# Causal attention in a two-layer kernel: the lower triangle is zeroed after the exponential by GpSimd instead of masked by matmuls before it

## The chip, the cores and the metric

One core of a Trainium2 chip runs the whole program. The metric is the device time of one execution in microseconds (us). The engines are TensorE (PE in the rows, PEld for its weight loads), VectorE (DVE), ScalarE (ACT), GpSimd (POOL) and SyncE (SP, which here issues most DMAs). Each runs its own list of instructions in order; they meet through semaphores.

## The reference, cut to what matters

```python
def _L0_attn_ref(x, Wqkv, bqkv, Wo, bo):        # x: 2 x 1024 x 512, 16 heads of 32
    kqv = (x @ Wqkv + bqkv).reshape(b, s, 3, NUM_HEADS, HEAD_SIZE)
    q, k, v = kqv[:, :, 0], kqv[:, :, 1], kqv[:, :, 2]
    scores = jnp.einsum('bsnh,btnh->bnst', k, q) / math.sqrt(HEAD_SIZE)
    ones = jnp.ones_like(scores)
    scores = jnp.triu(scores) + -10000.0 * jnp.tril(ones, k=-1)
    attn = jax.nn.softmax(scores, axis=2)
    out = jnp.einsum('bnkq,bknh->bqnh', attn, v)
    return out.reshape(b, s, -1) @ Wo + bo

x = L0_attn_x
xn = _layernorm(x)
x = x + attention(xn) + moe(xn)                  # 64 experts, 8 for each token, at most 256 tokens each
xn = _layernorm(x)
x = x + mamba(xn) + ternary_ffn(xn)
```

The softmax is causal: of each query only the keys up to its own position count. The router of the mixture of experts gives every token 8 slots in a table; the table says which token's row an expert gathers.

## The kernel before

The program runs phases one after the other, with a barrier of all engines between them: front (layer norm, projections, routing), attention, experts, combine, the input side of the Mamba layer, and scan with the ternary feed-forward layer. The change lies in the attention phase alone (`attention_phase`, and `attention_background`, which runs beside it).

**Turns.** Attention works in 8 turns: 4 groups of 4 heads (`HPG`) times 2 batches. `turns` runs the first six in a loop and the last two written out. A turn has 12 steps (`STEPS`): steps 0 to 3 are half 0 of the queries (columns 0 to 511) with key blocks 0 to 3, steps 4 to 11 are half 1 with key blocks 0 to 7. A key block has 128 keys. In 8 of the 12 steps (0 to 3 and 8 to 11) the key block meets the diagonal; there only the columns from the diagonal on are computed, so their widths are 512, 384, 256 and 128 (`width`). Steps 4 to 7 are 512 wide and lie above the diagonal.

**One step.** The transposed scores (keys on partitions, queries on columns) of the 4 heads come in two pairs: `scoresT(b, turn, n, pair)`, line 667, writes `st_ps` for two heads. On a diagonal step a second matmul (line 677) of the identity with `maskT` adds -2^127 to the block's lower triangle, where the key comes after the query. ScalarE then takes the exponential of the pair into `probs` (line 753), which has two buffers, by the step's parity. `values` (line 680) multiplies the probabilities by `v` into `o_ps` (which = 0) and by ones into `r_ps` (which = 1), eight matmul records each; `values(n, 0)` waits until both exponentials of step n are done. TensorE's order in step n is: scores pair 0 of step n, `values(n-1, 0)`, scores pair 1 of step n, `values(n-1, 1)`.

**The maxima of the next turn.** In all turns but the last, TensorE also computes the untransposed scores of the next turn in steps 4 to 9 (`piece`, line 650, 8 per step, with its own mask matmul at line 658, which stays), and VectorE takes their row maxima (line 780). The negated maxima are an additional row of `q`, so that the transposed scores come out with the maximum already taken off.

**VectorE besides.** After the maxima it makes one eighth of the ternary weights (`ternary`, lines 868 and 873), then the reciprocal of the sums (line 800) and the product (line 803). SyncE loads the next `q`, `k`, `v`, stores the output and the ternary weights.

**GpSimd.** It has no compute in this phase. Its whole list is `beside["scatter"]`: a load of the token numbers, then 128 indirect DMAs in a row (line 835), each of which writes one column of token numbers (128 of them) into the table, and a wait for all. The expert phase reads the table after the barrier.

Of the kernel before, what the change touches and what calls it, by code (L numbers as in the profile page):

```python
# [4 lines left out]
P = 128  # L5
# [3 lines left out]
NT = T // P  # L9
CH = 512  # L10
# [3 lines left out]
HPG = P // HD  # L14
NG = H // HPG
E, F, K, CAP = 64, 256, 8, 256
# [3 lines left out]
F32, F32R, BF16 = mybir.dt.float32, mybir.dt.float32r, mybir.dt.bfloat16  # L20
# [525 lines left out]
def attention_phase(nc, consts, qk_parts, v_rows, attnT, background):  # L546
# [5 lines left out]
    with ExitStack() as ctx:  # L552
# [8 lines left out]
        mask, maskT = sb("mask", [P, P], BF16), sb("maskT", [P, P], BF16)  # L561
# [15 lines left out]
             "pv_done", "taken", "recip_done", "out_done"))  # L577
        beside = background(ctx, sem)
# [70 lines left out]
        def _(pe):  # L649
# [17 lines left out]
            def scoresT(b, turn, n, pair):  # L667
                half, kb = STEPS[n]
                first, w = width(n)
                pe.wait_ge(probs_done, turn * NSTEPS * PAIRS + PAIRS * n + pair + 1)  # L670
                diagonal = P * kb == first
                for h in range(2):
                    i = 2 * pair + h
                    mm = nc.tensor.matmul(st_ps[:, pair, h, 0:w], k[0:QROWS + 1, b, i, P * kb:P * (kb + 1)],
                                          q[0:QROWS + 1, b, i, first:first + w], start=True, stop=not diagonal)
                    if diagonal:
                        mm = nc.tensor.matmul(st_ps[:, pair, h, 0:P], ident_b[:, :], maskT[:, :], start=False, stop=True)  # L677
                mm.then_inc(scoresT_ready, 1)

            def values(b, turn, n, which):  # L680

                half, kb = STEPS[n]
                first, w = width(n)
                if which == 0:
                    pe.wait_ge(probs_done, turn * NSTEPS * PAIRS + PAIRS * (n + 1) + 2)
                if kb == 0:
                    pe.wait_ge(taken, turn * 4 + 2 * half + which + 1)
                for i in range(HPG):
                    c = slice(HD * i, HD * (i + 1))
                    mm = nc.tensor.matmul((o_ps, r_ps)[which][c, first - CH * half:CH],  # L690
                                          v[:, b, kb, c] if which == 0 else ones[:, :],
                                          probs[:, n % 2, i, 0:w], start=(kb == 0), stop=(first + P == CH * (half + 1)))
                mm.then_inc(pv_done, 1)
# [27 lines left out]
            pe.wait_ge(consts_loaded, 64)  # L721
# [9 lines left out]
        def _(act):  # L731
# [3 lines left out]
            act.dma_start(maskT[:, :], consts["maskT"]).then_inc(consts_loaded, 16)  # L735
# [74 lines left out]
        @block.gpsimd  # L810
        def _(pool):
            beside["scatter"](pool)
# [4 lines left out]
def attention_background(nc, consts, table, slot_of, ffn_wT, scales, tern_d):  # L817


    def prepare(ctx, sem):  # L820
# [5 lines left out]
        tokens_loaded, scattered, below_done, tern_done = (  # L826
            sem(f"back_{n}") for n in ("tokens_loaded", "scattered", "below_done", "tern_done"))
        w_loaded, tern_stored = ([sem(f"back_{n}{b}") for b in range(2)] for n in ("w_loaded", "tern_stored"))

        def scatter(pool):  # L830
            pool.dma_start(tokens[:, :], consts["tokens"]).then_inc(tokens_loaded, 16)
            pool.wait_ge(tokens_loaded, 16)
            for t in range(NT):
                for k in range(K):
                    pool.indirect_dma_start(table, bass.IndirectOffsetOnAxis(ap=slot_of[:, t, k:k + 1], axis=0),
                                            tokens[:, t:t + 1], None).then_inc(scattered, 16)
            pool.wait_ge(scattered, 16 * NT * K)
# [37 lines left out]
        return {"scatter": scatter, "load": load, "store": store, "finish": finish, "start": start, "ternary": ternary}  # L875
# [1323 lines left out]
```

## Time and profile before

| quantity | value |
|---|---|
| runs of the kernel before | 3032.46, 3037.42, 3057.61 us; median 3037.42 us |
| profiled execution | 3032.84 us, its span 3031.0 us, mean granted TensorE clock 0.891 of full |
| busy over the span | PE 78%, DVE 71%, ACT 40%, POOL 57% |
| attention phase | from about 240 us to about 704 us; the transposed scores run from 289.9 us to 694 us |
| one middle turn | about 52 us; the last turn about 38 us |

The page gives shares of the whole span; phases with unlike limits are averaged in them. What decides here is read from the attention phase: from the timeline of TensorE and ScalarE in a middle turn and in the last one, from the groups of instructions between 290 and 700 us, and from the rows of GpSimd. A row of the timeline gives start, length, engine, line, operation, tiles, shapes and the number of instructions merged; in brackets stands how long the engine had been idle and what released it. "issue" is time in which the engine waited for nothing that the profile shows.

### The profile page before, as it was taken

What the parts mean: (1) busy time and instruction counts of PE and PEld (TensorE: products, weight loads), DVE (VectorE), ACT (ScalarE), POOL (GpSimd) and SP (SyncE); (2) the same over time, 40 slices, a digit from 0 to 9 for tenths busy, and PEclk for the clock granted to TensorE, in tenths of its full rate; (3) what the DMA queues carried; (4) which work ended last, traced back from release to release, by engine and by line L of the source; (5) the groups of instructions that cost most, each with busy time, mean ns of one, the idle gap of its engine ahead of it and who ended that gap; (6) DMA issues with size and microseconds to landing.
All of it is one profiled execution on the core that took longest, in us unless ns stands there. A gap on an engine that the chain in (4) does not pass through costs nothing. (4 is left out here: it accounts for less than half of the span.)

```text
span 3031.0 us, 39810 instructions
## 1 busy us (share of the span) xinstructions
PE 2353.8 (78%) x13163; PEld 1605.7 (53%) x13163; DVE 2157.1 (71%) x2686; ACT 1219.4 (40%) x1946; POOL 1721.4 (57%) x953
## 2 busy tenths in 40 slices
PE   6985999995999999995658777217867776785886
PEld 5763444444888898882226555105524543552553
DVE  5475777763665666654564776359999999999998
ACT  2110444343545555541223555325544444553443
POOL 0005730003777777767730444448887887887886
PEclk9985999997999999997778888559978997997998
DMA  6625446354888888868953232389877886986772
GB/s 249 238 108 131 99 112 180 97 146 161 259 268 267 262 270 268 264 216 277 325 191 124 114 128 88 129 207 243 219 190 208 218 217 169 231 226 169 230 199 73
DMA packets 312386, 588.83 MB, mean 194 GB/s; under 512 B 32129, under 2 KB 131729, under 8 KB 307138
## 3 DMA queue, kind: packets, MB, share of 16 engines
q1 hardware_dynamic: 281730, 516.57, 56.7%
q0 software_dynamic: 24672, 67.27, 7.9%
q10 hardware_dynamic: 5856, 3.41, 0.5%
q8 instruction: 64, 1.05, 0.2%
q14 instruction: 64, 0.52, 0.1%
HBM read 460.79 MB, written 126.22 MB: 194 GB/s over the span
## 5 line engine op out<-in xcount | busy, mean ns | idle before, releaser
L1929 POOL TENSOR_TENSOR scan_inp<-scan_ub,scan_bc 128x2048 f32<-128x2048 f32 x128 | 583.8, 4561 | 203.4 <-DVE scan_kept L2041 155.3
L1907 ACT ACTIVATE scan_decay<-scan_dtb,scan_a 128x512 f32<-128x512 f32 x512 | 351.9, 688 | 250.8 <-DVE scan_state L2041 190.1
L1961 PE MATMUL scan_ug_ps<-scan_xc,scan_tern_ug 128*128 128x256 f32 x2048 | 299.6, 303 | 133.7 <-DVE scan_h L2062 130.9
L1961 PEld LDWEIGHTS scan_ug_ps<-scan_xc,scan_tern_ug 128*128 128x128 f32 x2048 | 275.0, 206 | 200.9 <-issue 199.9
L992 POOL TENSOR_TENSOR moe_gu_lo<-moe_gu_in,moe_gu_hi 128x2048 fp32r<-128x2048 f32 x64 | 296.0, 4625 | 72.6 <-ACT moe_gu_hi L1073 72.0
L753 ACT ACTIVATE att_probs<-att_st_ps 128x1024 f32<-128x1024 f32 (+1 forms) x192 | 154.8, 810 | 302.7 <-PE att_st_ps L677 206.9
L2053 DVE TENSOR_TENSOR scan_out<-scan_state,scan_bc 128x512 f32<-128x512 f32 x384 | 258.0, 672 | 13.3 <-PE scan_y_ps L1990 12.1
L2041 DVE TENSOR_TENSOR_SCAN scan_state<-scan_decay,scan_inp 128x512 f32<-128x512 f32 x192 | 230.0, 1220 | 31.3 <-POOL scan_inp L1929 20.5
L2041 DVE TENSOR_TENSOR_SCAN scan_state<-scan_decay,scan_carry,scan_inp 128x512 f32<-128x512 f32 x192 | 241.7, 1281 | 8.9 <-ACT scan_decay L1907 5.6
L982 POOL COPY moe_index<-moe_tokens_of 128x2 uint32 (+1 forms) x64 | 72.3, 1130 | 305.7 <-DVE moe_tokens_of L1101 304.6
L780 DVE TENSOR_REDUCE att_top<-att_s_ps 128x1 f32<-128x512 f32 (+3 forms) x256 | 148.0, 590 | 121.1 <-PE att_s_ps L658 65.3
L1121 DVE TENSOR_TENSOR moe_h<-moe_act_g,moe_gu_ps 128x512 f32<-128x512 f32 x64 | 44.0, 688 | 224.2 <-PE moe_gu_ps L1029 217.1
L1586 POOL TENSOR_TENSOR min_fix<-min_ex,min_fix 128x1024 f32<-128x1024 f32 x16 | 45.4, 2860 | 259.3 <-DVE min_fix L1643 259.3
L1990 PE MATMUL scan_y_ps<-scan_out,scan_sel 128*32 128x512 f32 x1024 | 152.6, 671 | 32.5 <-POOL scan_out L1936 32.5
L655 PE MATMUL att_s_ps<-att_k,att_q 96*128 96x512 f32 (+3 forms) x384 | 149.3, 444 | 33.4 <-DMA att_k<-qk_parts 21.8
L1210 POOL DMA_INDIRECT comb_yg<-y_rows,row_of x128 | 136.2, 1064 | 60.1 <-issue 37.5
L1029 PE MATMUL moe_gu_ps<-moe_xt_lo,moe_gu_hi 128*128 128x256 f32 x1024 | 170.2, 289 | 0.0
L1936 POOL TENSOR_TENSOR scan_out<-scan_kept,scan_bc 128x512 f32<-128x512 f32 x128 | 163.8, 1280 | 10.7 <-DVE scan_kept L2041 10.7
L986 POOL DMA_INDIRECT moe_xg<-xn_rows,moe_index x128 | 124.4, 972 | 72.3 <-POOL moe_index L982 50.9
L1029 PE MATMUL moe_gu_ps<-moe_xt_hi,moe_gu_hi 128*128 128x256 f32 x1024 | 165.2, 284 | 0.0
L1029 PE MATMUL moe_gu_ps<-moe_xt_hi,moe_gu_lo 128*128 128x256 f32 x1024 | 165.1, 284 | 0.0
L1432 PE MATMUL min_acc<-min_xc,in_hi 128*128 128x512 f32 x512 | 143.5, 413 | 16.6 <-DMA min_xc<-xnT_lo 16.6
(232 smaller groups left out, 5557.4 us busy)
## 6 DMA issues: line engine op xcount, KB each, us to landing
scan_tern_ug<-tern SPq DMA_DIRECT2D x128, 512.0 KB, 8.0
moe_gu_in<-in_w_gate SPq DMA_DIRECT2D x64, 512.0 KB
moe_gu_in<-in_w_up SPq DMA_DIRECT2D x64, 512.0 KB
moe_d_in<-in_w_down SPq DMA_DIRECT2D x64, 512.0 KB, 3.4
y_rows<-moe_y SPq DMA_DIRECT2D x64, 512.0 KB, 4.7
scan_dtb<-m_dt SPq DMA_DIRECT2D x128, 256.0 KB, 6.1
scan_ub<-m_u SPq DMA_DIRECT2D x128, 256.0 KB, 9.3
scan_tern_down<-tern SPq DMA_DIRECT2D x128, 256.0 KB, 6.5
```

Of the source, the lines that this page charges most:

```text
L655: mm = nc.tensor.matmul(s_ps[:, u % 2, 0:e - a], q[0:QROWS, b, i, P * j:P * (j + 1)], k[0:QROWS, b, i, a:e], start=True, stop=not diagonal)
L753: nc.scalar.activation(probs[:, n % 2, 2 * pair:2 * pair + 2, 0:w], st_ps[:, pair, :, 0:w], ACT.Exp, scale=SCALE).then_inc(probs_done, 1)
L780: nc.vector.reduce_max(dst, s_ps[:, u % 2, 0:e - a], AX_X).then_inc(top_taken, 1)
L992: nc.gpsimd.tensor_tensor(gu_lo[:, b], gu_in[:, b], f32(gu_hi[:, b]), ALU.subtract).then_inc(gu_lo_done, 1)
L1029: mm = nc.tensor.matmul(gu_ps[:, b, w, f, :], (gu_hi, gu_lo)[wa][:, b, w, k, P * f:P * (f + 1)], (xt_hi, xt_lo)[xa][:, b, k, :], start=(q ...
L1907: nc.scalar.activation(decay[:, Q % 2], dtb[:, d % 2, j], ACT.Exp, scale=a_sb[:, CG * d + j, g:g + 1]).then_inc(decay_done, 1)
L1929: nc.gpsimd.tensor_tensor(inp[:, k % 2], ub[:, d % 2], bc[:, (n * SG + g) % BCS, 0, :].unsqueeze(1).broadcast_to([P, CG, CH]), ALU.mult).t ...
L1936: nc.gpsimd.tensor_tensor(out[:, Q % OUTS], state_of(Q), bc[:, (n * SG + g) % BCS, 1, :], ALU.mult).then_inc(pool_out_done, 1)
L1961: mm = nc.tensor.matmul(ug_ps[:, which], tern_ug[:, F % 4, which, P * k:P * (k + 1)], xc[:, part, k, SUB * sub:SUB * (sub + 1)], start=(k ...
L1990: nc.tensor.matmul(y_ps[CPS * j:CPS * (j + 1), :], sel[:, :], out[:, (CG * k + j) % OUTS, :], start=False, stop=(g == SG - 1)).then_inc(ou ...
L2041: nc.vector.tensor_tensor_scan(state_of(Q), decay[:, Q % 2], inp[:, Q // CG % 2, Q % CG], carry[:, q:q + 1] if n % 2 else 0.0, ALU.mult, A ...
L2053: nc.vector.tensor_tensor(out[:, Q % OUTS], state_of(Q), bc[:, (n * SG + g) % BCS, 1, :], ALU.mult).then_inc(out_done, 1)
```

## The change

The transposed scores get no mask matmul any more, on diagonal steps either. The exponential is taken of the unmasked block, so the lower triangle of the first 128 columns of `probs` holds numbers that don't belong there. After both exponentials of a diagonal step, GpSimd runs one `affine_select` over these 128 columns of the 4 heads (128 partitions x 512 elements, in place): it keeps an element where its column is at least its partition's number, and writes 0 elsewhere. It then signals `zeroed`, on which `values(n, 0)` waits in addition. `maskT` and its load go. The 128 scatters no longer run in a row from the start of the phase: two of them follow each of the 64 selects on GpSimd's queue, and the wait for all stands at the end. `sem_inc(part_begun)` is one semaphore instruction ahead of each two; nobody waits for it.

```diff
@@ attention_phase
-        mask, maskT = sb("mask", [P, P], BF16), sb("maskT", [P, P], BF16)
+        mask = sb("mask", [P, P], BF16)
+        zeroed = sem("zeroed")
+        DIAGONALS = [n for n, (half, kb) in enumerate(STEPS) if P * kb >= CH * half]
@@ scoresT (TensorE)
-                diagonal = P * kb == first
                 for h in range(2):
                     i = 2 * pair + h
                     mm = nc.tensor.matmul(st_ps[:, pair, h, 0:w], k[0:QROWS + 1, b, i, P * kb:P * (kb + 1)],
-                                          q[0:QROWS + 1, b, i, first:first + w], start=True, stop=not diagonal)
-                    if diagonal:
-                        mm = nc.tensor.matmul(st_ps[:, pair, h, 0:P], ident_b[:, :], maskT[:, :], start=False, stop=True)
+                                          q[0:QROWS + 1, b, i, first:first + w], start=True, stop=True)
@@ values (TensorE)
                 if which == 0:
                     pe.wait_ge(probs_done, turn * NSTEPS * PAIRS + PAIRS * (n + 1) + 2)
+                    if n in DIAGONALS:
+                        pe.wait_ge(zeroed, turn * len(DIAGONALS) + DIAGONALS.index(n) + 1)
@@ start of the phase
-            pe.wait_ge(consts_loaded, 64)
+            pe.wait_ge(consts_loaded, 48)
-            act.dma_start(maskT[:, :], consts["maskT"]).then_inc(consts_loaded, 16)
@@ GpSimd
-            beside["scatter"](pool)
+            beside["ready"](pool)
+            for turn in range(2 * NG):
+                for n in DIAGONALS:
+                    pool.wait_ge(probs_done, turn * NSTEPS * PAIRS + PAIRS * (n + 1) + 2)
+                    here = probs[:, n % 2, :, 0:P]
+                    nc.gpsimd.affine_select(here, here, [[0, HPG], [1, P]], ALU.is_ge, 0.0, base=0,
+                                            channel_multiplier=-1).then_inc(zeroed, 1)
+                    beside["scatter"](pool, turn * len(DIAGONALS) + DIAGONALS.index(n), 2 * NG * len(DIAGONALS))
+            beside["scattered"](pool)
@@ attention_background
-        def scatter(pool):
+        def ready(pool):
             pool.dma_start(tokens[:, :], consts["tokens"]).then_inc(tokens_loaded, 16)
             pool.wait_ge(tokens_loaded, 16)
-            for t in range(NT):
-                for k in range(K):
-                    pool.indirect_dma_start(table, bass.IndirectOffsetOnAxis(ap=slot_of[:, t, k:k + 1], axis=0),
-                                            tokens[:, t:t + 1], None).then_inc(scattered, 16)
+        def scatter(pool, part, parts):
+            pool.sem_inc(part_begun, 1)
+            for n in range(part * NT * K // parts, (part + 1) * NT * K // parts):
+                t, k = divmod(n, K)
+                pool.indirect_dma_start(table, bass.IndirectOffsetOnAxis(ap=slot_of[:, t, k:k + 1], axis=0),
+                                        tokens[:, t:t + 1], None).then_inc(scattered, 16)
+        def scattered_all(pool):
             pool.wait_ge(scattered, 16 * NT * K)
```

## Rows read from the trace of the kernel before

**Rows 1.** The page: its first line.

```profile
span 3031.0 us, 39810 instructions
```

**Rows 2.** Windows view: two attention turns of unlike kind; the first row names the columns.

```profile
core 0: us, PE busy (x) PEld busy (x) DVE busy (x) ACT busy (x) POOL busy (x), PEclk, DMA share, GB/s
...
500.00:552.00 52.00, 50.32 (x352) 23.55 (x352) 37.95 (x59) 21.40 (x28) 0.00 (x0) 1.00 0.54 141
...
657.00:700.00 43.00, 37.00 (x308) 14.90 (x300) 21.07 (x13) 22.89 (x32) 0.00 (x0) 0.98 0.28 86
```

**Rows 3.** Groups of instructions in the attention phase: the mask matmuls of the transposed scores.

```profile
L677 PE MATMUL att_st_ps<-att_maskT,att_ident_b 128*128 128x128 bf16 x256 | 58.6, 235 | 0.0
```

**Rows 4.** Timeline, TensorE, one middle turn: start, length, line, tiles; value matmuls of steps.

```profile
505.40 1.07 PE L690 MATMUL att_o_ps<-att_probs,att_v 128*32 128x512 f32 x8 [0.17 <-ACT att_probs L753]
...
514.19 0.43 PE L690 MATMUL att_o_ps<-att_probs,att_v 128*32 128x128 f32 x8
...
552.33 0.64 PE L690 MATMUL att_o_ps<-att_probs,att_v 128*32 128x256 f32 x8
...
553.96 0.42 PE L690 MATMUL att_o_ps<-att_probs,att_v 128*32 128x128 f32 x8
```

**Rows 5.** Timeline, ScalarE, same turn: the exponentials of steps 0, 1, 10 and 11.

```profile
503.33 2.83 ACT L753 ACTIVATE att_probs<-att_st_ps 128x1024 f32<-128x1024 f32 x3
507.25 0.81 ACT L753 ACTIVATE att_probs<-att_st_ps 128x768 f32<-128x768 f32 x1 [1.09 <-PE att_st_ps L677]
...
551.14 0.60 ACT L753 ACTIVATE att_probs<-att_st_ps 128x512 f32<-128x512 f32 x1 [0.84 <-PE att_st_ps L677]
...
553.53 0.38 ACT L753 ACTIVATE att_probs<-att_st_ps 128x256 f32<-128x256 f32 x1 [0.63 <-PE att_st_ps L677]
```

**Rows 6.** Timeline, TensorE, last turn: score pairs without and with mask, value matmuls.

```profile
680.73 0.73 PE L674 MATMUL att_st_ps<-att_q,att_k 97*128 97x512 f32 x2
681.40 1.06 PE L690 MATMUL att_r_ps<-att_probs,att_ones 128*32 128x512 f32 x8
...
684.25 0.50 PE L674 MATMUL att_st_ps<-att_q,att_k 97*128 97x512 f32 x1
...
685.11 1.06 PE L690 MATMUL att_r_ps<-att_probs,att_ones 128*32 128x512 f32 x8
...
686.85 1.06 PE L690 MATMUL att_o_ps<-att_probs,att_v 128*32 128x512 f32 x8
...
694.57 0.43 PE L690 MATMUL att_o_ps<-att_probs,att_v 128*32 128x128 f32 x8
```

**Rows 7.** Timeline: scatters on GpSimd beside VectorE's ternary work, and free of it.

```profile
343.80 3.67 DVE L873 SCALAR_TENSOR_TENSOR back_tern<-back_w,scales,back_below 128x1024 f32<-128x1024 f32 x3
...
344.36 1.56 POOL L835 DMA_INDIRECT table<-back_tokens,slot_of  x1 [0.31 <-issue]
...
347.48 0.95 POOL L835 DMA_INDIRECT table<-back_tokens,slot_of  x1 [0.30 <-issue]
```

**Rows 8.** Groups of GpSimd over the whole kernel, shapes apart: the prices at hand.

```profile
L1936 POOL TENSOR_TENSOR scan_out<-scan_kept,scan_bc 128x512 f32<-128x512 f32 x128 | 163.8, 1280 | 10.7 <-DVE scan_kept L2041 10.7
...
L982 POOL COPY moe_index<-moe_tokens_of 128x2 uint32<-128x2 uint32 x4 | 0.8, 192 | 305.7 <-DVE moe_tokens_of L1101 304.6 <-PE moe_xt_ps L1015 1.1
...
L175 POOL MEMSET front_zero_row<- 1x512 f32 x1 | 0.5, 514 | 0.0
```

**Rows 9.** Timeline of the expert phase: GpSimd and VectorE operations in each other's way.

```profile
1002.46 4.62 POOL L992 TENSOR_TENSOR moe_gu_lo<-moe_gu_in,moe_gu_hi 128x2048 fp32r<-128x2048 f32 x1 [2.06 <-ACT moe_gu_hi L1073]
...
1005.18 2.99 DVE L1123 TENSOR_TENSOR moe_d_lo<-moe_d_in,moe_d_hi 128x1024 fp32r<-128x1024 f32 x1
...
1007.04 1.17 POOL L982 COPY moe_index<-moe_tokens_of 128x2 uint32 x1
```

**Rows 10.** Windows view in the scan phase, same columns as in rows 2.

```profile
2138.00:2146.00 8.00, 3.31 (x20) 2.64 (x20) 7.93 (x13) 3.25 (x9) 6.82 (x4) 0.96 1.06 202
2146.00:2153.00 7.00, 6.84 (x27) 4.30 (x28) 6.71 (x10) 2.88 (x8) 5.01 (x5) 0.56 0.99 305
```

More of the change, by code:

```diff
@@ L825, in prepare @@
         below = sb("below", [P, 3, EIGHTH], F32)
-        tokens_loaded, scattered, below_done, tern_done = (
-            sem(f"back_{n}") for n in ("tokens_loaded", "scattered", "below_done", "tern_done"))
+        tokens_loaded, scattered, part_begun, below_done, tern_done = (
+            sem(f"back_{n}") for n in ("tokens_loaded", "scattered", "part_begun", "below_done", "tern_done"))
         w_loaded, tern_stored = ([sem(f"back_{n}{b}") for b in range(2)] for n in ("w_loaded", "tern_stored"))
-        def scatter(pool):
+        def ready(pool):
             pool.dma_start(tokens[:, :], consts["tokens"]).then_inc(tokens_loaded, 16)
             pool.wait_ge(tokens_loaded, 16)
-            for t in range(NT):
-                for k in range(K):
-                    pool.indirect_dma_start(table, bass.IndirectOffsetOnAxis(ap=slot_of[:, t, k:k + 1], axis=0),
-                                            tokens[:, t:t + 1], None).then_inc(scattered, 16)
+        def scatter(pool, part, parts):
[5 more added lines that the diff above has]
+        def scattered_all(pool):
             pool.wait_ge(scattered, 16 * NT * K)
@@ L874, in ternary @@
                                                ALU.is_gt, ALU.subtract).then_inc(tern_done, 1)
-        return {"scatter": scatter, "load": load, "store": store, "finish": finish, "start": start, "ternary": ternary}
+        return {"ready": ready, "scatter": scatter, "scattered": scattered_all, "load": load, "store": store, "finish": finish, "start": start, "ternary": ternary}
     return prepare
```

## Prediction

> **What bounds the kernel now.** I read the page's first line for the base [rows 1], then the attention phase alone, since nothing else is touched. The windows view says which engine sets the pace there: in a middle turn TensorE is busy 50.3 of 52 us, VectorE 38.0, ScalarE 21.4, GpSimd 0; in the last turn, which has no maxima to make, TensorE is busy 37.0 of 43 us (that window also holds the turn's idle end) [rows 2]. So a microsecond taken from TensorE's list is a microsecond gained, and one in which TensorE waits is lost. Then I read TensorE's and ScalarE's timelines of one turn for the place where the new wait is put: between the second exponential of a step and the value matmuls of that step. In step 0 ScalarE's three merged exponentials of 2.83 us begin at 503.33; the third of them is the 0.81 us one of step 1 (as the next row has it), so the second exponential of step 0 ends at about 505.35, and the value matmuls begin at 505.40 [rows 4, 5]. In step 11 the exponential ends at 553.53 + 0.38 = 553.91 and the value matmuls begin at 553.96 [rows 4, 5]. There is no slack at these two places: 0.05 us is the bare hand-over. In step 10 it is 552.33 - 551.74 = 0.59 us [rows 4, 5].
>
> **What goes.** 256 mask matmuls, 235 ns each in the groups [rows 3]. They are pipelined, so their length is not their price. The price is the distance from the start of a pair of score matmuls to the value matmuls behind it, both 512 wide: 685.11 - 684.25 = 0.86 us with masks, 681.40 - 680.73 = 0.67 us without [rows 6]. So a pair gives back 0.19 us; 16 masked pairs in a turn, 8 turns: 24 us at most. The load of `maskT` lies ahead of the phase's first matmul beside larger loads and counts as nothing; if it were on the path, its absence would only help a little.
>
> **What comes: the select.** Its price is not in the trace. From below: a GpSimd memset that only writes 512 elements (of one partition) took 0.514 us; from above: a two-input operation of exactly 128x512 took 1.280 us [rows 8]. The select reads one tensor and writes one, and has an index to compute and a comparison to make, so I take 1.0 us, a little above the middle (0.90). Since software could make the comparison dearer, I also carry twice the two-input price, 2.56 us, as the far end. The Trainium skill, GPSIMD Engine Reference, section 3.1, gives for a tight loop without data-dependent branches 1.8 cycles an element, 768 ns for 512 elements; with that estimate in place of 1.0 the sum below would be some 12 us less. Two hand-overs (ScalarE to GpSimd, GpSimd to TensorE) of 0.05 us or somewhat more each make 0.15: the select adds 1.15 us between exponential and values.
>
> **What moves: the scatters.** A scatter holds GpSimd for 0.95 us with 0.30 us before it [rows 7]. Two of them follow every select on the same queue: 2 x 1.25 = 2.5 us before GpSimd can begin the next. So on successive diagonal steps GpSimd needs 0.95 + 0.30 twice, plus 1.0 and about 0.1: one step each 3.6 us. TensorE's own steps are shorter: steps 1 to 3 take 514.19 - 505.40 = 8.79 us, 2.93 each, and step 11 only 553.96 - 552.33 = 1.63 us [rows 4]. Here GpSimd becomes the bound of the narrow steps, and what TensorE saves on masks there is lost in the wait. Before, the scatters ran beside TensorE and delayed nobody. Their new last ones, 2.5 us behind the last select, are covered by the reciprocal and the stores at the phase's end; uncovered they would cost 2.5 us and a landing, once.
>
> **The sum for a middle turn,** delay at the start of each step's first value matmuls. Step 0: 1.15 - 0.05 = +1.1. Steps 1 to 3: 3 x 3.6 - 8.8 = +2.0 (the second exponential of step 1 ends 508.06 - 505.40 = 2.66 us after values of step 0 begin, less 0.19 for the mask: as late as GpSimd is free) [rows 4, 5]. Steps 4 to 7: nothing waits for GpSimd, but TensorE is busy without pause, so nothing is made up. Steps 8 and 9: wide and filled with maxima, the select is hidden; four pairs give back 4 x 0.19 = 0.76 us, half of which I let VectorE's maxima take: -0.4. Step 10: 1.15 - 0.59 = +0.55. Step 11: 3.6 - 1.63 = +1.97. Together +5.2; seven such turns +36.5. Last turn: step 0 and steps 1 to 3 as before, +3.1; steps 9 to 11 now have no maxima to hide anything, 3 x 3.6 - (694.57 - 686.85 = 7.72) = +3.1 [rows 6]; +6.2. Together +42.7 us.
>
> **Two costs of company.** First, GpSimd and VectorE stand in each other's way. A VectorE subtraction that began at 1005.18 beside a GpSimd one (1002.46 to 1007.08) took 2.99 us and ended 1.09 us after it, and the GpSimd copy behind took 1.17 us [rows 9] where four alone took 0.192 [rows 8]. A scatter beside the three 1.2 us ternary operations took 1.56 us instead of 0.95 [rows 7]. The ternary work lies in steps 10 and 11 of every turn but the last, just where two selects and two scatters are on the path. I take 1.2 us a turn (two half waits of 0.3 for the selects, one stretched scatter of 0.6), 7 turns: +8.4. These rows agree with the rule of the Trainium skill, SBUF — State Buffer, section "Who interferes with whom": the shared port pair is locked for a whole instruction, and the later one waits. By the rule the waits could be whole operations of 1.2 us, 2.4 a turn, which would add some 13 us to the sum. Second, the clock: it was granted in full through both turns, at 97% and 86% busy [rows 2]; in the scan phase it fell after 8 us in which TensorE was busy 3.31 [rows 10]. From step 10 to step 0 of the next turn TensorE now stands still for about half the time. If it runs at the lower level for a few microseconds there, work of 1 to 2 us takes twice as long; I take +1 a turn, +8, with 0 and +24 as ends.
>
> **Forecast.** 42.7 + 8.4 + 8 = +59 us on the profiled execution's 3032.84 us: 3092 us. Median and profiled execution of before differ by 4.6 us, which I leave in the range.
>
> **Rivals.** (1) The select is cheap: 0.51 us, no lock, no clock loss. Then it adds 0.66, GpSimd's step is 3.1 us, a middle turn costs 0.6 + 0.5 - 0.4 + 0.1 + 1.5 = 2.3 and the last 2.7: +19, 3052 us. For it: the memset row. Against it: a memset reads nothing. (2) Not slower: the scatters don't hold back the select (GpSimd takes the next one while descriptors are still being made) and the select is as short as the small copy, 0.19 us. Then it adds 0.35 only where slack was nil, steps 0 and 11 (+0.6 a turn), the other 12 pairs give back 2.3, and a turn gains about 1.6: 3020 us. It decides only if both hold: with the select at 1.0 us the two zero-slack steps alone cost 2.2. Against it: the gap before every scatter in rows 7 and the copies' and subtractions' places in rows 9 show one list, worked in order. Over 1% faster is nearly shut out: all masks are worth 24 us. (3) The select is dear, 1.28 to 2.56 us. At 1.28 the same steps give 7.0 a turn and 8.3 in the last: +57, with company 3106 us; at 2.56 the step is 5.15 us, 14.5 a turn and 17: +119, with company 3168 us. (4) The clock stays low from step 10 to step 3 of every turn: +24 in place of +8, 3108 us. For it: rows 10; against it: much of that stretch is GpSimd's wait, which hides slow matmuls.
>
> **Chances.** Forecast within 3072 to 3115, clock rival (4) with it: 0.58. Dear select beyond that: 0.14. Cheap select: 0.20, centred on 3052 and reaching 3070. Not slower: 0.08. The range 3050 to 3145 leaves out the rival of no loss and the upper half of the dear one, and half of the cheap select's lower tail. A measurement of this kernel can tell about 1%, 30 us. Against 3037, slower by over 1% (above 3067): 0.58 + 0.14 + 0.03 of the cheap case = 0.75; within 1%: the rest of the cheap case and most of rival (2), 0.22; faster: 0.03.
>
> **What the changed profile would show.** TensorE's largest new wait should be the value matmuls' wait for the select, in steps 0 to 3, 10 and 11, and scarcely one in 8 and 9; selects near 1.0 us; start of one select to the next 3.6 us in steps 1 to 3 and 11; a middle turn near 58 us instead of 52; pair to values 0.67 us at width 512 on steps with slack; GpSimd busy all through the attention phase, the front and all later phases unchanged. I would be wrong if the selects' spacing is set by the exponentials and not by the scatters, if the select's own length is outside 0.5 to 1.3 us, or if the turn's length grows without a wait for GpSimd beside it (clock or VectorE).

## The result and the profile after

| | before | after |
|---|---|---|
| runs, median | 3037.6 us (3032.46 to 3057.61) | 3085.36 us (3080.69 to 3087.12) |
| after over before | | 1.0144, 95% interval [1.0104, 1.0184] |
| profiled execution | 3032.84 us | 3086.68 us |
| first to last value matmuls of the attention phase | 294.04 to 694.57 = 400.53 us | 293.05 to 743.92 = 450.87 us |

The profiled execution grew by 53.8 us, 50.3 of them between the first and the last value matmuls of attention. From there to the first instruction that computes in the expert phase it is 20.8 us before and 21.1 after. The other 3.5 us lie outside attention: the first value matmuls come 1.0 us sooner, and the expert phase, which the change doesn't touch, takes 662.7 us instead of 657.5. Over all 14 traces of this document that phase takes 655.5 to 662.7 us, so this part is not put down to the change.

The page's first line, to set beside [rows 1]:

```profile
span 3084.9 us, 39493 instructions
```

Windows over a middle turn and the last one, each from the value matmuls of its step 0, columns as in [rows 2]:

```profile
525.90:584.67 58.77, 51.91 (x322) 22.43 (x322) 40.16 (x59) 21.40 (x29) 23.18 (x24) 0.91 0.54 129
705.22:743.92 38.70, 33.88 (x218) 10.71 (x219) 10.10 (x8) 17.49 (x24) 18.40 (x21) 0.88 0.38 95
```

The middle turn (turn 4) has 31 matmul rows fewer than such a turn of before, and still lasts 58.8 us instead of 52.3. TensorE idles for 6.9 us in it, and the granted clock is 0.91, where it was 1.00. Groups on GpSimd in the phase (last columns: busy us, mean ns, idle time before), and the largest wait of TensorE's matmuls for GpSimd (us in total, times, longest):

```profile
L846 POOL DMA_INDIRECT table<-back_tokens,slot_of x128 | 137.1, 1071 | 32.8 <-issue 32.8
L817 POOL TENSOR_SCALAR_AFFINE_SELECT att_probs<-att_probs 128x512 f32<-128x512 f32 x64 | 48.1, 752 | 287.9 <-ACT att_probs L753 287.6
```

```profile
PE att_o_ps L691 <- POOL att_probs L817: 41.3, 42, 5.2
```

The timeline where turn 3 passes into turn 4 shows most of what happened:

```profile
517.63 1.23 POOL L846 DMA_INDIRECT table<-back_tokens,slot_of  x1 [0.16 <-issue]
...
518.59 4.04 DVE L886 SCALAR_TENSOR_TENSOR back_tern<-back_w,scales,back_below 128x1024 f32<-128x1024 f32 x3
519.16 1.54 POOL L846 DMA_INDIRECT table<-back_tokens,slot_of  x1 [0.30 <-issue]
...
520.72 0.84 POOL L817 TENSOR_SCALAR_AFFINE_SELECT att_probs<-att_probs 128x512 f32<-128x512 f32 x1
...
521.61 0.42 PE L691 MATMUL att_o_ps<-att_probs,att_v 128*32 128x128 f32 x8 [2.51 <-POOL att_probs L817]
...
525.13 0.63 POOL L817 TENSOR_SCALAR_AFFINE_SELECT att_probs<-att_probs 128x512 f32<-128x512 f32 x1 [0.39 <-ACT att_probs L753]
...
525.90 1.99 PE L691 MATMUL att_o_ps<-att_probs,att_v 128*32 128x512 f32 x8 [0.69 <-POOL att_probs L817]
```

Step 11: two scatters, stretched beside VectorE's ternary operations, end at 520.70; only then can the select run, and TensorE has stood still for 2.51 us. Step 0: the eight value matmuls take 1.99 us where those of [rows 4] took 1.07: the granted clock is 0.50 over them, the lower of its two levels, 1.2 GHz. And in steps 2 and 3 of turn 3 the selects follow each other at the pace of GpSimd's own list, 478.75 - 475.68 = 3.07 us:

```profile
475.68 0.65 POOL L817 TENSOR_SCALAR_AFFINE_SELECT att_probs<-att_probs 128x512 f32<-128x512 f32 x1
...
476.50 0.97 POOL L846 DMA_INDIRECT table<-back_tokens,slot_of  x1 [0.17 <-issue]
...
477.78 0.96 POOL L846 DMA_INDIRECT table<-back_tokens,slot_of  x1 [0.30 <-issue]
...
478.75 0.65 POOL L817 TENSOR_SCALAR_AFFINE_SELECT att_probs<-att_probs 128x512 f32<-128x512 f32 x1
```

One turn, turn 6, lasted 62.7 us. In its step 10 the select met VectorE's six ternary operations, just as the second of them had begun:

```profile
690.70 2.06 DVE L881 TENSOR_SCALAR back_below<-back_w,scales 128x1024 f32<-128x1024 f32 x3
...
691.39 5.45 POOL L817 TENSOR_SCALAR_AFFINE_SELECT att_probs<-att_probs 128x512 f32<-128x512 f32 x1 [1.33 <-ACT att_probs L753]
...
692.68 3.66 DVE L886 SCALAR_TENSOR_TENSOR back_tern<-back_w,scales,back_below 128x1024 f32<-128x1024 f32 x3
...
696.99 1.08 PE L691 MATMUL att_o_ps<-att_probs,att_v 128*32 128x256 f32 x8 [5.15 <-POOL att_probs L817]
```

The select takes 0.63 us alone. Here it begins at 691.39 and ends at 696.84, half a microsecond after the last of the six.

The last turn has a stall of its own. The second scatter behind the select of step 0 is the 114th of the 128; it waits 2.98 us, and the select of step 1 stands behind it:

```profile
709.12 1.40 POOL L846 DMA_INDIRECT table<-back_tokens,slot_of  x1 [2.98 <-issue]
710.54 0.64 POOL L817 TENSOR_SCALAR_AFFINE_SELECT att_probs<-att_probs 128x512 f32<-128x512 f32 x1
...
711.33 1.51 PE L691 MATMUL att_o_ps<-att_probs,att_v 128*32 128x384 f32 x8 [0.64 <-ACT att_probs L753]
```

**Turns, step by step.** Distances in us from the value matmuls of one step to those of the next (start to start of the matmuls on L690 before, L691 after), turn 3, a middle one; the last column runs to step 0 of the next turn:

| | 1 | 2 | 3 | 4 to 7 | 8 | 9 | 10 | 11 | next 0 | turn |
|---|---|---|---|---|---|---|---|---|---|---|
| before | 3.37 | 2.71 | 2.71 | 23.69 | 6.35 | 5.28 | 2.82 | 1.63 | 3.78 | 52.34 |
| after | 4.83 | 3.50 | 3.07 | 23.66 | 6.34 | 5.08 | 2.98 | 4.09 | 4.29 | 57.84 |

Turns 0 to 5 are 5.0 to 6.5 us longer than before, turn 6 is 10.6, the last 6.0; together 50.3.

### The profile page after: what moved, and what is told of

It is laid out like the page before. It is cut to its first block and busy times, and to the rows that moved or that the text cites. A ratio compares the mean times of both kernels' runs of the same rounds, so it can differ in the third digit from the quotient of the medians.

```text
span 3084.9 us, 39493 instructions
## 1 busy us (share of the span) xinstructions
PE 2364.1 (77%) x12907; PEld 1596.0 (52%) x12907; DVE 2167.9 (70%) x2686; ACT 1218.0 (39%) x1946; POOL 1781.4 (58%) x1017
## 3 DMA queue, kind: packets, MB, share of 16 engines
q1 hardware_dynamic: 281730, 516.57, 56.3%
q10 hardware_dynamic: 5712, 3.38, 0.5%
## 5 line engine op out<-in xcount | busy, mean ns | idle before, releaser
L817 POOL TENSOR_SCALAR_AFFINE_SELECT att_probs<-att_probs 128x512 f32<-128x512 f32 x64 | 48.1, 752 | 287.9 <-ACT att_probs L753 287.6
L1949 POOL TENSOR_TENSOR scan_out<-scan_kept,scan_bc 128x512 f32<-128x512 f32 x128 | 163.8, 1280 | 10.6 <-DVE scan_kept L2054 10.6
L1136 DVE TENSOR_TENSOR moe_d_lo<-moe_d_in,moe_d_hi 128x1024 fp32r<-128x1024 f32 x64 | 162.1, 2533 | 0.0
```

The source lines that it names most:

```text
L1136: nc.vector.tensor_tensor(d_lo[:, b], d_in[:, b], f32(d_hi[:, b]), ALU.subtract).then_inc(d_lo_done, 1)
L1949: nc.gpsimd.tensor_tensor(out[:, Q % OUTS], state_of(Q), bc[:, (n * SG + g) % BCS, 1, :], ALU.mult).then_inc(pool_out_done, 1)
```

## The experiments

The theory is that four things make the 5.5 us of such a turn: the select on the path, the scatters that hold back the next select, VectorE on the port, and the clock. The rivals make one of them the whole. Distances below are those of the table, in each kernel's own trace; edits are against the kernel after unless said otherwise.

**What the masks are worth.**

```diff
@@ kernel before, scoresT: all masks of the transposed scores go, no select, scatters in a row as before
-                    if diagonal:
-                        mm = nc.tensor.matmul(st_ps[:, pair, h, 0:P], ident_b[:, :], maskT[:, :], start=False, stop=True)
```

> Masking of the transposed scores is left out altogether: no mask matmuls, no select; the scatters run in a row from the start as in the kernel before. What it computes of attention is therefore not causal. Theory (TensorE sets the pace, each masked pair costs it up to 0.19 us): 128 pairs, up to 24 us less than the kernel before, minus what VectorE's maxima take back in steps 8 and 9: 3014 to 3025 us, ratio 0.992 to 0.996, a middle turn of 49.5 to 50.5 us. Rival (the masks were hidden behind the exponentials, so that the select bought nothing): 3037 us, ratio 1.00.

0.9967 [0.9951, 0.9984]: a little less gain than the 0.992 to 0.996 expected. A middle turn takes 50.7 us (TensorE busy 47.94):

```profile
503.47:554.17 50.70, 47.94 (x321) 21.20 (x322) 38.25 (x59) 21.19 (x29) 0.00 (x0) 1.00 0.56 145
```

TensorE's list is 2.6 us shorter, but the turn only 1.6: steps 8 and 9 together give 0.2 of the 0.76 that 0.19 a pair would make. A select that cost nothing at all would thus have made the kernel a third of a per cent faster.

**The deal without the select.** The kernel before with the two scatters behind each diagonal step's exponentials:

```diff
             for turn in range(2 * NG):
                 for n in DIAGONALS:
                     pool.wait_ge(probs_done, turn * NSTEPS * PAIRS + PAIRS * (n + 1) + 2)
-                    here = probs[:, n % 2, :, 0:P]
-                    nc.gpsimd.affine_select(here, here, [[0, HPG], [1, P]], ALU.is_ge, 0.0, base=0,
-                                            channel_multiplier=-1).then_inc(zeroed, 1)
                     beside["scatter"](pool, turn * len(DIAGONALS) + DIAGONALS.index(n), 2 * NG * len(DIAGONALS))
@@ values and scoresT as in the kernel before
```

> The kernel before with its mask matmuls and no select; GpSimd waits for the exponentials of each diagonal step and then issues two scatters, as in the changed kernel. TensorE waits for nobody new. Theory: dealing the scatters costs nothing by itself: 3037 us, ratio 0.998 to 1.002. Rival (scatters spread over the phase disturb VectorE or the loads, or their late end delays the table): above 3045 us.

0.9997 [0.9982, 1.0012], middle turn 52.24 us. The scatters cost only through what is queued behind them.

**The scatters out of the selects' way.**

```diff
-                    beside["scatter"](pool, turn * len(DIAGONALS) + DIAGONALS.index(n), 2 * NG * len(DIAGONALS))
+                    if DIAGONALS.index(n) == 3:
+                        beside["scatter"](pool, turn, 2 * NG)
```

> The changed kernel, but the scatters don't follow each select: 16 of them stand behind the select of step 3 of each turn, where steps 4 to 7 need no select for some 25 us. Theory (the two scatters behind a select hold back the next one, and their stalls also cost the clock and the port waits): a middle turn of 53 us, steps 10 to 11 and 11 to 0 back to 2.2 and 4.5 us, clock granted in full between turns: 3040 to 3050 us, ratio to before 1.001 to 1.004. Rival (the select's own length on the path is what costs, scatters are innocent): above 3075 us, ratio above 1.012.

1.0174 [1.0155, 1.0193]: the expectation fell. The rival's number came, but not for its reason, for the scatters are not innocent. Step by step the mechanism is there: turn 4 has 2.67, 2.55 and 2.89 us to steps 2, 3 and 11, where the kernel after has 3.42, 3.07 and 4.09, and the turn 55.1 instead of 58.8. But the clock still falls at each seam, step 10 of turn 6 still takes 7.89 us, and the last turn is 11.6 us longer than in the kernel after:

```profile
713.00 1.25 POOL L847 DMA_INDIRECT table<-back_tokens,slot_of  x1 [8.03 <-issue]
...
732.65 0.65 POOL L817 TENSOR_SCALAR_AFFINE_SELECT att_probs<-att_probs 128x512 f32<-128x512 f32 x1
733.45 1.08 PE L691 MATMUL att_o_ps<-att_probs,att_v 128*32 128x512 f32 x4 [13.51 <-POOL att_probs L817]
```

Scatter number 114 waits 8.03 us, the fourteen behind it come about 1.3 us apart, and the select of step 8 comes last. Without maxima, steps 4 to 7 of the last turn are 13 us long, not 24. Number 114 waits in every kernel here, 2.98 us in the two kernels before and after.

**Masks and select together.**

```diff
+                    if diagonal:
+                        mm = nc.tensor.matmul(st_ps[:, pair, h, 0:P], ident_b[:, :], maskT[:, :], start=False, stop=True)
```

> The changed kernel with its mask matmuls put back: masks, select and dealt scatters all at once. Theory (under the stalls TensorE's saving is lost, and only steps 8 and 9 keep it): 3086 to 3095 us, ratio to before 1.016 to 1.019. Rival (the saving adds to the stalls one to one): 24 us over the changed kernel, 3109 us, ratio 1.0235.

1.0264 [1.0246, 1.0281], above both. Turn 5, which has no stall at either end, takes 57.70 us, where the kernel after takes 57.84: what the masks give back is lost again in the wait for GpSimd. From first to last value matmuls it is 31.6 us more than after, and 24.7 of that are two stalls where the loop over the first six turns goes round, turns 1 to 2 and 3 to 4, 16.65 us instead of 4.3:

```profile
413.88 0.79 PE L676 MATMUL att_st_ps<-att_q,att_k 97*128 97x512 f32 x1 [6.91 <-issue]
...
422.20 0.29 PE L679 MATMUL att_st_ps<-att_maskT,att_ident_b 128*128 128x128 bf16 x1 [4.85 <-issue]
```

No engine releases TensorE there.

**The clock.** Filler matmuls into a bank that nobody reads at the time keep TensorE busy before the two waits:

```diff
                 if which == 0:
+                    for _ in range({0: 3, NSTEPS - 1: 8}.get(n, 0)):
+                        nc.tensor.matmul(s_ps[:, 1, :].rearrange("p (r c) -> p r c", c=P), ident_b[:, :],
+                                         mask[:, :].unsqueeze(1).broadcast_to([P, CH // P, P]), start=True, stop=True)
```

> The changed kernel, but TensorE multiplies constants into an unused PSUM bank just ahead of its waits for the selects of step 11 (eight matmuls of 512 columns, about 1.7 us) and step 0 (three). Theory (the idle time there costs the clock, which then halves TensorE's speed in steps 0 and 1): clock granted in full through all turn seams, the values of step 1 follow those of step 0 after 3.3 to 3.7 us in place of 4.7 to 5.2, a middle turn of 56 us in place of 57.9: 12 to 18 us less than the changed kernel, 3068 to 3074 us. Rival (the slow step 1 has another cause, or the added matmuls only lengthen the path): 3085 us or more.

1.0135 [1.0104, 1.0167], hardly less than the 1.0144 of the kernel after: the 12 to 18 us expected for the whole did not come, only 6.8 us from first to last value matmuls. But a middle turn takes 56.2 to 56.4 us, as expected, at full clock:

```profile
517.21:573.41 56.20, 50.78 (x333) 22.11 (x333) 39.10 (x59) 21.18 (x28) 22.79 (x24) 1.00 0.54 131
```

Turn 3 has 3.21, 3.61, 3.07 to steps 1 to 3, together 9.89 instead of 11.40 us, and the rest unchanged. So the lower clock costs 1.5 us in turn 3; turns 1 to 5 are 1.4 to 2.6 us shorter. In the last turn TensorE still waits 3.80 us for the select of step 1, behind scatter 114; the clock fell there all the same and cost more (43.3 us instead of 38.7), which is why the total moves little.

**VectorE on the port.**

```diff
-                nc.vector.tensor_scalar(below[:, n], w[:, b, n], scales[:, LESS_BOUND + n:LESS_BOUND + n + 1], None,
+                nc.vector.tensor_scalar(below[:, n, 0:2], w[:, b, n, 0:2], scales[:, LESS_BOUND + n:LESS_BOUND + n + 1], None,
-                nc.vector.scalar_tensor_tensor(tern[:, b, n], w[:, b, n], scales[:, BOUND + n:BOUND + n + 1], below[:, n],
+                nc.vector.scalar_tensor_tensor(tern[:, b, n, 0:2], w[:, b, n, 0:2], scales[:, BOUND + n:BOUND + n + 1], below[:, n, 0:2],
```

> The changed kernel with VectorE's six ternary operations of each turn cut to 2 columns of 1024; the ternary weights are left out with that (a constant 0 stands in most of them). Theory (these operations and GpSimd's selects and scatters block each other): no select above 0.7 us, scatters of step 10 at 0.96 us, values of step 11 follow those of step 10 after 3.1 us in place of 4.1, the 5.4 us select of the seventh turn is gone: at least 7 x 1.0 + 4.9 = 12 us less than the changed kernel, up to 28 us if the clock then stays up too: 3057 to 3073 us. Rival (GpSimd is slow there by itself): 3080 us or more.

1.0129 [1.0099, 1.0159], between the expectation (3057 to 3073 us) and the rival (3080) with 3078 us; from first to last value matmuls it is 9.2 us less than after, of at least 12 expected. Where the ternary work had been, the mechanism shows. Step 11 comes 3.05 us after step 10 in place of 4.09, and turn 6 has 3.07 in step 10 in place of 7.89. The scatter that ahead of step 11 took 1.54 us takes 0.96:

```profile
515.27 0.96 POOL L846 DMA_INDIRECT table<-back_tokens,slot_of  x1 [0.30 <-issue]
516.24 0.65 POOL L817 TENSOR_SCALAR_AFFINE_SELECT att_probs<-att_probs 128x512 f32<-128x512 f32 x1
516.95 0.43 PE L691 MATMUL att_o_ps<-att_probs,att_v 128*32 128x128 f32 x8 [1.48 <-POOL att_probs L817]
```

The clock still falls, so it isn't the stretched scatters alone that starve TensorE.

**Both.** The two edits above together:

> The changed kernel with both suspected costs of company taken away at once: TensorE multiplies constants while it waits in steps 11 and 0, and VectorE's ternary operations are cut to 2 columns (the ternary weights are left out with that). If the two costs add: a middle turn of 55.2 to 55.4 us, against 56.3 and 56.7 us with one of them away and 57.9 us with both there; what then remains over the 52.3 us of before is select and scatters in steps 0 to 3 and 11. Ratio to before 1.007 to 1.010. Rival (they are one cost seen twice): no shorter than the shorter of the two.

1.0107 [1.0073, 1.0141], and the middle turn goes from 57.8 over 56.3 to 55.5 us, both a little above what was expected; the rival (one cost seen twice) is refuted:

```profile
525.53:581.02 55.49, 50.71 (x333) 22.10 (x333) 33.97 (x59) 21.18 (x28) 21.03 (x24) 1.00 0.53 132
```

Together they take away 2.3 of the 5.5 us. Singly it was 1.5 and 1.0; the missing 0.3 is the filler's own, which here outlasts the select of step 11 (that step takes 3.34 us, not 3.06). Without it the select and the scatters ahead of it, less the masks, are left with about 3.0 us a turn. Some of that is VectorE again: its product (L803 of the kernel after, not a ternary operation) stretches a scatter ahead of step 2's select to 1.51 us, and that step takes 3.61 us in turn 3 instead of 3.07.

**The select only where it has no slack.** Masks in six diagonal steps, the select in 0 and 11:

```diff
-        DIAGONALS = [n for n, (half, kb) in enumerate(STEPS) if P * kb >= CH * half]
+        DIAGONALS = [0, 11]
@@ masks on all other diagonal steps, scatters behind step 0 of the first seven turns
```

> The complement: selects only in steps 0 and 11, where the exponential ends just as the values begin, mask matmuls in the six other diagonal steps; the scatters of a turn behind the select of step 0, far from the next select. Theory (these two of eight selects carry nearly all that is left of the loss, with the clock they cost): 0.8 us at step 0, 1.3 at step 11, about 2 for the clock, 3.5 to 4 us a turn: 26 to 32 us over the kernel before, ratio 1.008 to 1.011. Rival (the loss goes by the number of selects, 2 of 8): ratio 1.002 to 1.004.

1.0101 [1.0070, 1.0133]: two selects out of eight keep most of the loss (39.7 of the 50.3 us from first to last value matmuls), with the low clock at every seam. Step 11 takes 2.66 us in turns 0, 2 and 4 but 5.02 in turns 1, 3, 5 and 6, where the select is kept out by the ternary operations:

```profile
399.97 3.66 DVE L891 SCALAR_TENSOR_TENSOR back_tern<-back_w,scales,back_below 128x1024 f32<-128x1024 f32 x3
...
400.68 3.46 POOL L821 TENSOR_SCALAR_AFFINE_SELECT att_probs<-att_probs 128x512 f32<-128x512 f32 x1 [27.35 <-ACT att_probs L757]
...
404.19 0.66 PE L694 MATMUL att_o_ps<-att_probs,att_v 128*32 128x128 f32 x8 [3.44 <-POOL att_probs L821]
```

**The select only where it is hidden.** The other way round:

```diff
+        DIAGONALS = [1, 2, 3, 8, 9]
@@ masks in steps 0, 10 and 11
-                    beside["scatter"](pool, turn * len(DIAGONALS) + DIAGONALS.index(n), 2 * NG * len(DIAGONALS))
+                    if n == 3 and turn < 2 * NG - 1:
+                        beside["scatter"](pool, turn, 2 * NG - 1)
```

> Both ways of masking: selects in steps 1, 2, 3, 8 and 9, where some time lies between exponential and values, mask matmuls in steps 0, 10 and 11; all scatters of a turn (18 or 19, turns 1 to 7) behind the select of step 3. Theory (a select costs only where its 0.63 us and its hand-overs exceed the slack): steps 1 to 3 and 9 a little shorter than before, 0.3 to 0.6 us a turn, clock in full: ratio to the kernel before 0.998 to 1.000. Rival (every select costs, through its port or its latency): ratio above 1.005.

0.9989 [0.9969, 1.0008]. The clock stays full in the middle turns, and each takes 51.8 to 52.0 us. Turn 6, with scatter 114 in it, takes 54.9, and the last turn 33.4 instead of 32.7:

```profile
631.77 0.95 POOL L851 DMA_INDIRECT table<-back_tokens,slot_of  x1 [7.95 <-issue]
...
650.40 0.65 POOL L821 TENSOR_SCALAR_AFFINE_SELECT att_probs<-att_probs 128x512 f32<-128x512 f32 x1
```

**The same with room for scatter 114.** 18 scatters behind step 3 of each of the first six turns, then 12 and 8:

```diff
+        FROM = [0, 18, 36, 54, 72, 90, 108, 120, 128]
-                    if n == 3 and turn < 2 * NG - 1:
-                        beside["scatter"](pool, turn, 2 * NG - 1)
+                    if n == 3:
+                        beside["scatter"](pool, FROM[turn], FROM[turn + 1])
```

> As the kernel with the select in steps 1, 2, 3, 8 and 9 and all scatters behind step 3 (0.9989 of the kernel before), but the scatters are dealt 18 to each of the first six turns, 12 to the seventh and 8 to the last, so that the one that waits some 8 us (the 114th) has only eleven others beside it in its turn. Theory (that long wait, which held back the select of step 8, was all that this kernel still lost): the seventh turn falls from 54.9 to about 51.9 us, the last stays at 32.7 or less, ratio 0.997 to 0.999. Rival (any scatter that is put behind a select costs, wherever it lies): the last turn grows by 1 us or more and the ratio is 0.999 to 1.001.

0.9987 [0.9968, 1.0006]. Turn 6 takes 51.93 us, the last 32.64. The scatter still waits, but the select of step 8 has its engine free in time:

```profile
631.42 0.96 POOL L852 DMA_INDIRECT table<-back_tokens,slot_of  x1 [7.65 <-issue]
...
645.08 0.63 POOL L822 TENSOR_SCALAR_AFFINE_SELECT att_probs<-att_probs 128x512 f32<-128x512 f32 x1 [5.12 <-ACT att_probs L758]
```

From first to last value matmuls it is 397.78 us, 2.75 less than before. This is the best of these versions that do the whole work, and the timed runs don't tell it from the kernel before.

**The select by pairs.** Each pair of heads gets its own select and its own wait in `values`; masks in 10 and 11; 14 scatters behind step 3 and 8 behind step 9 of the first six turns, until all 128 are out. The edit is against the kernel before:

```diff
+                for pair in range(PAIRS):
+                    pool.wait_ge(probs_done, turn * NSTEPS * PAIRS + PAIRS * n + pair + 3)
+                    here = probs[:, n % 2, 2 * pair:2 * pair + 2, 0:P]
@@ values, which == 0, ahead of heads 0 and 2
+                        pe.wait_ge(zeroed, PAIRS * (turn * len(DIAGONALS) + DIAGONALS.index(n)) + i // 2 + 1)
```

> A version meant to beat both kernels. Selects in steps 0 to 3, 8 and 9, one for each pair of heads (128x256), right behind that pair's exponential; the value matmuls wait for each pair by itself, so the first two heads start while the second pair is still being zeroed; mask matmuls in steps 10 and 11, where VectorE's ternary work would block a select; in turns 1 to 6, 14 scatters stand behind step 3 and 8 behind step 9. Theory (mask saving kept wherever the select is hidden): a middle turn of 51.3 to 51.7 us against 52.3, clock in full, 4 to 8 us less than before: ratio 0.997 to 0.999. Rival (64 more GpSimd operations in VectorE's way or another late select): ratio above 1.001.

1.0046 [1.0028, 1.0064], a miss; the number is the rival's. The eight scatters behind step 9 are stretched to as much as 2.09 us and run into the select of step 0:

```profile
405.70 2.09 POOL L853 DMA_INDIRECT table<-back_tokens,slot_of  x1 [0.30 <-issue]
...
409.37 0.96 POOL L853 DMA_INDIRECT table<-back_tokens,slot_of  x1 [0.31 <-issue]
410.34 1.12 POOL L822 TENSOR_SCALAR_AFFINE_SELECT att_probs<-att_probs 128x256 f32<-128x256 f32 x3
410.81 2.27 PE L694 MATMUL att_o_ps<-att_probs,att_v 128*32 128x512 f32 x8 [3.35 <-POOL att_probs L822]
```

Clean of this it was seen in one middle turn only: turn 6, which has no scatters, takes 51.85 us, where the kernel before takes 52.15.

**The wait by pairs alone,** in the kernel before:

```diff
-                if which == 0:
-                    pe.wait_ge(probs_done, turn * NSTEPS * PAIRS + PAIRS * (n + 1) + 2)
                 for i in range(HPG):
+                    if which == 0 and i % 2 == 0:
+                        pe.wait_ge(probs_done, turn * NSTEPS * PAIRS + PAIRS * n + i // 2 + 3)
```

> The kernel before with one edit: the value matmuls of a step wait for each pair's exponential by itself. It tells how much of the kernel with selects by pairs comes from the split wait alone. Theory: only steps 0 and 11 have no slack, so at most 0.3 us a turn: ratio 0.999 to 1.000. Rival (the split wait is the whole gain): the same ratio as the kernel with selects by pairs.

1.0058 [1.0034, 1.0082], another miss: 0.999 to 1.000 was expected. It lies near the ratio of the selects by pairs, as the rival had it, but that kernel's trace has no such stall. Undisturbed turns are as before, but the loop's two back edges stall, as with masks and select together, and matmuls run at the lower clock for some 34 us behind each:

```profile
404.31 0.79 PE L674 MATMUL att_st_ps<-att_q,att_k 97*128 97x512 f32 x1 [4.37 <-issue]
...
411.01 0.29 PE L677 MATMUL att_st_ps<-att_maskT,att_ident_b 128*128 128x128 bf16 x1 [3.23 <-issue]
```

The traced execution took 3072.95 us, the most of nine whose median is 3050.92, so a typical one loses about half as much; no trace shows where. Both kernels that stall have a longer list of TensorE instructions in the loop than the kernel before has. What TensorE waited for, the profile doesn't say. One of the two queues that carry instructions (q8) moved 4 packets between 395 and 430 us here, 3 with masks and select together, 1 in the kernel after and none before; the other moved 1 in each. That speaks for the loading of instructions, but it is not shown.

## Why the prediction was right

Forecast were +59 us on the profiled execution, 3092 us; it took 3086.68, which is +53.8. The signs of the mechanism are there: the wait of TensorE's values for the select, the select's full cost in steps 0 and 11, almost none in 8 and 9. "A middle turn near 58 us" is not one of them, although it measured 57.8: the prediction's own terms add up to 7.4 us a turn, 59.7 us, and 58 fits only the 5.2 us without VectorE and the clock. The single terms were less exact than their sum. Turn 3:

| term | forecast | measured |
|---|---|---|
| step 0 | +1.1 | 4.29 - 3.78 = +0.5 |
| steps 1 to 3 at full clock | +2.0 | 9.89 (with filler) - 8.79 = +1.1 |
| steps 8 and 9 | -0.4 | -0.2 |
| step 10 | +0.55 | +0.2 |
| step 11, with VectorE on the port | +1.97 + 1.2 | 4.09 - 1.63 = +2.5 |
| clock | +1 | 11.40 - 9.89 = +1.5 |
| turn | +7.4 | +5.5 |

That the total came so near is in part luck. Seven turns of 5.5 us and the last with 6.0 would be 44.5 us; the other 9 are for the most part the extra 5.1 of turn 6, which the prediction had not foreseen, and 3.5 outside attention. With 0.63 us for the select the same terms give 0.7 + 0.9 - 0.4 + 0.2 + 1.6 = +3.0 a turn before VectorE and the clock. Turn 3 without those two (2.5 us) has 3.0 as well: the model of the turn was right and the price put into it was not.

- **The select** is the term that was mis-sized: 0.63 us, not 1.0. It lay nearer to the memset of [rows 8] (0.514) than to the two-input operation (1.280), and I had put it above the middle. The whole of it went wrong the same way in steps 0, 1 to 3, 10 and 11, since it is part of each. The Trainium skill, GPSIMD Engine Reference, section 3.1, would have given 0.77 us for a tight loop; the trace is below that too, though much nearer.
- **The scatters** hold GpSimd as forecast: 0.97 and 0.96 us, 0.30 between them. With the short select the step is 3.07 us and not 3.6. Taking them out of the way gave back 0.75, 0.52 and 1.20 us in steps 2, 3 and 11 of turn 4; in step 11 a part of it is VectorE's, which had stretched them.
- **The masks** are worth 1.6 us a turn where no select stands in the way, half of the 16 x 0.19 = 3.0 that I had called the most, and nothing where it does. The rival of no loss needed a gain of 2.3 us from twelve pairs; it could not have come.
- **VectorE on the port:** 1.04 us in step 11 of an ordinary turn against 1.2 forecast. I had not foreseen that a select could be kept out by a whole series, once 4.9 us in turn 6. The rule in the Trainium skill, SBUF — State Buffer, section "Who interferes with whom", is that the one that comes later waits for a whole instruction; the trace shows a wait for five in a row, one just begun and the four behind it. VectorE's product, which the forecast had left out, cost another 0.5 us in step 2 of turn 3 once the clock was full (3.61 us, not 3.07).
- **The clock** was +1.5 us, not +1. It fell at the seam as forecast and came back ahead of the value matmuls of step 1, in the last turn ahead of those of step 2; the rival that carried it to step 3 of every turn, +3, is refuted. (Of full clock before, the prediction read 1.00 and 0.98 in [rows 2]; the 0.98 covers idle time behind the last turn.) I had expected step 0's low clock to be hidden by GpSimd; its value matmuls (1.99 us) are not.
- **The last turn** came to +6.0. The forecast for the same steps is 5.1 and 1 for the clock (its +6.2 has 1.1 for step 0, which lies ahead of them), and it was met by errors that cancel: steps 1 to 3 lost 4.5 us, not 2.0 and the clock, since scatter 114 held back the select of step 1 and the clock was low until after it, and steps 9 to 11 lost 1.7, not 3.1.
- **Outside the turns** the front and the hand-over to the expert phase are within 1 us, as forecast. The expert phase was 5.2 us longer, which was not.

## What to carry to other kernels

Before work is moved from the busiest engine to an idle one, look for the steps without slack: there the whole latency of the idle engine's instruction and two hand-overs are added, however short the removed work was, and what was saved on the other steps may buy nothing. An engine that was free because it had a long undemanding list is not free once something urgent is queued behind that list: give that list a place where the gap is longer than its longest wait, not its mean one. And a wait on TensorE can cost more than its length: here 2.5 us of standstill in step 11 and 0.7 ahead of step 0 were followed by 1.4 to 2.6 us lost to the lower clock.

## What the hardware showed that was not expected

- The 114th indirect scatter on GpSimd waits, in every kernel: 2.98 us before and after, 4.4 without masks, 7.0 to 8.1 in the five versions that give the scatters in longer runs behind one select. What it waits for, the profile doesn't say. In these traces it costs only where a select is queued behind it: step 8 of the last turn of one of them took 16.8 us, and in the kernel after it made a part of the 6.11 us to step 1 of the last turn, where it was 3.38 before.
- A select that begins inside a series of VectorE operations can be kept out to the end of the series: 5.45 us beside five operations and 3.46 us beside three for 0.63. In other turns it came between them (516.83, 0.63 us, beside ternary operations), so the same code gives step 11 2.66 us or 5.02. A scatter can meet the same: four of the dealt ones without a select took 4.86 to 4.96 us, at no cost there.
- A scatter beside VectorE's product (L803) took 1.76 us ahead of step 1 in turns 2, 3, 4 and 6, against 0.96.
- Two kernels with a few more instructions in the loop's body on TensorE stood still for 6.9 to 11.8 us at each of the loop's two back edges, with the lower clock behind it. That these instructions are the cause is not shown.
